# Routed experts in gathered blocks of 128 pairs instead of over all tokens

### What does this kernel compute?

```python
def _experts(x_flat, Wg, Wu, Wd):
    g = jax.nn.silu(jnp.einsum('nc,eci->nei', x_flat, Wg))
    u = jnp.einsum('nc,eci->nei', x_flat, Wu)
    return jnp.einsum('nei,eic->nec', g * u, Wd)

E, K, I, S = (8, 2, 256, 1)
shared = jnp.mean(_experts(xf, sWg, sWu, sWd), axis=1)
logits = xf @ Wgate + expert_bias
probs = jax.nn.softmax(logits, axis=-1)
topk_p, topk_i = jax.lax.top_k(probs, K)
topk_p = topk_p / jnp.sum(topk_p, axis=-1, keepdims=True)
comb = jnp.sum(jax.nn.one_hot(topk_i, E, dtype=xf.dtype) * topk_p[..., None], axis=1)
routed = jnp.einsum('ne,nec->nc', comb, _experts(xf, Wg, Wu, Wd))
...
x = x + jnp.tanh(g_ffn[0]) * (x_attention + shared + routed)
```

### What was edited?

The shared expert stays as it was, in two halves of the tokens. For the routed ones the kernel now finds, on chip, where each of the 1024 pairs goes: ranks within each expert by products with triangular matrices of ones, lists of rows and shares by products with one-hot matrices. The pairs are worked in 15 blocks of up to 128: one block for each expert and 7 extra ones for experts with more than 128 pairs, whose expert number is read into a register of TensorE. The number of blocks is fixed; places without a pair read some row and add to 128 spare rows behind the output. The normalised rows are written to a table in DRAM, and a block gathers its rows with an indirect DMA, turns them, multiplies them in plain fp32 with the raw weights (rows stationary, weights moving, gate and up in one product of 512 columns), turns the hidden rows, multiplies down, scales by the share and adds to the output in DRAM with an indirect DMA that accumulates. The weights of all eight experts have a place of their own on chip (`raw`, 12 MB), and so need no split and no second buffer. The buffers of the second attention (`qb`, `kb` and others) and of the routing are laid into space that is free at the time. The output has 128 more rows, which are cut off afterwards.

```diff
-STEPS = E + 1
 GU = 2 * KC * I
 WE = GU + IC * C
+EXTRA = 7
+BLOCKS = E + EXTRA
+ORDER = (2, 3, 4, 5, 6, 7, 0, 1)
+QS, FS = TT, 6
...
+        sp.wait_ge(a.row_ready, TT)
+        sp.dma_start(w2[:], w_ln2.partition_broadcast(P)).then_inc(angles_in, 16)
         sp.wait_ge(rope_added, 4)
         sp.dma_start(wo_raw, w_wo).then_inc(wo_in, 16)
-        for n in range(STEPS):
-            if n == 0:
-                sp.wait_ge(rope_added, G + 1)
-                sp.wait_ge(kr_ready, 1)
-            elif n == 1:
-                sp.wait_ge(b.pv_done, NSTEPS)
-            else:
-                sp.wait_ge(gu_rest, n - 1)
-            sp.dma_start(gu_raw[n % 2], w_experts[n, :, 0:GU]).then_inc(gu_in[n % 2], 16)
-            if n >= 2:
-                sp.wait_ge(d_rest, n - 1)
-            sp.dma_start(d_raw[n % 2], w_experts[n, :, GU:WE]).then_inc(d_in[n % 2], 16)
-        for t in range(TT):
-            sp.wait_ge(added, TT * (STEPS - 1) + t + 1)
-            sp.dma_start(out[:, t], x_tok[:, t]).then_inc(stored, 16)
+        sp.wait_ge(rope_added, G + 1)
+        sp.wait_ge(kr_ready, 1)
+        sp.dma_start(gu_raw, w_shared[:, 0:GU]).then_inc(gu_in, 16)
+        sp.dma_start(d_raw, w_shared[:, GU:WE]).then_inc(d_in, 16)
+        def load_experts(n):
+            for e in ORDER[3 * n:3 * n + 3]:
+                sp.dma_start(raw[:, e * WE:(e + 1) * WE], w_routed[e]).then_inc(slots_in[n], 16)
+        load_experts(0)
+        sp.wait_ge(shared_rest, 1)
+        sp.dma_start(home[:, 0:CONSTS], routing).then_inc(angles_in, 16)
+        sp.wait_ge(b.score_sum, HG * NSTEPS)
+        load_experts(1)
+        sp.wait_ge(down_sum, TT)
+        for i in range(TT):
+            t = B_TILES[i]
+            sp.wait_ge(added, i + 1)
+            sp.dma_start(out[t * P:(t + 1) * P], x_tok[:, t]).then_inc(stored, 16)
+        load_experts(2)
         sp.wait_ge(stored, TT * 16)
+        sp.wait_ge(accumulated, BLOCKS * 16)
...
-        for n in range(STEPS):
-            pool.wait_ge(hid_main, n + 1)
-            nc.gpsimd.tensor_tensor(hT[:, n % 2, 1], hidden, hT[:, n % 2, 0].bitcast(F32),
...
+        def gather(k):
+            pool.wait_ge(gather_ready, k + 1)
+            if k >= 4:
+                pool.wait_ge(x_cols_turned, k - 3)
+            nc.gpsimd.indirect_dma_start(
+                x_rows[:, k % 4], None, rows_table,
+                bass.IndirectOffsetOnAxis(ap=gather_at[:, k:k + 1], axis=0)).then_inc(rows_in[k % 4], 16)
+        def scatter(k):
+            pool.wait_ge(scatter_ready, k + 1)
+            pool.wait_ge(block_scaled, k + 1)
+            if k:
+                pool.wait_ge(accumulated, 16 * k)
+            else:
+                pool.wait_ge(stored, 16 * TT)
+            nc.gpsimd.indirect_dma_start(
+                out, bass.IndirectOffsetOnAxis(ap=scatter_at[:, k:k + 1], axis=0), o_rows[:, k % 2], None,
+                compute_op=ALU.add).then_inc(accumulated, 16)
...
+        hidden_rest(0)
+        pool.wait_ge(value_ready, 1)
+        for c, part in ((3, high), (4, middle), (5, low)):
+            nc.gpsimd.tensor_tensor(value_at(c), value_at(0), part.unsqueeze(2).broadcast_to([P, TT * E, QS]),
+                                    ALU.mult).then_inc(value_more, 1)
+        hidden_rest(1)
+        pool.wait_ge(b.pv_done, NSTEPS)
+        for n in range(2):
+            pool.wait_ge(y_stored[n], 2 * 16)
+        for k in range(3):
+            gather(k)
+        for k in range(BLOCKS):
+            if k + 3 < BLOCKS:
+                gather(k + 3)
+            scatter(k)
...
+            act.dma_start(rows_table[t * P:(t + 1) * P], normed[:, i % 2]).then_inc(y_stored[i % 2], 16)
...
+        def shared_silu(half):
+            at = SHARED_HALVES[half]
+            act.wait_ge(gate_sum, half + 1)
+            nc.scalar.activation(silu[:, :, at], half_bank(2 * half), ACT.Silu).then_inc(silu_done, 1)
+        def shared_main(half):
+            at = SHARED_HALVES[half]
+            act.wait_ge(hidden_done, half + 1)
+            act.wait_ge(b.proj_sum, TT)
+            nc.scalar.activation(hT[:, 0, :, at], hidden[:, :, at], ACT.Copy).then_inc(hid_main, 1)
+        def block_columns(k):
+            act.wait_ge(x_cols_turned, k + 1)
+            if k >= 2:
+                act.wait_ge(up_sum, k + 1)
+            nc.scalar.activation(x_cols[:, k % 2], chunks(bank[4 + k % 2]), ACT.Copy).then_inc(x_cols_moved, 1)
+        def block_gate(k):
+            act.wait_ge(up_sum, k + 3)
+            if k >= 2:
+                act.wait_ge(hidden_done, k + 1)
+            nc.scalar.activation(act_x[:, k % 2], bank[2 + k % 2][:, 0:I], ACT.Silu).then_inc(silu_done, 1)
+        def block_output(k):
+            act.wait_ge(down_sum, TT + k + 1)
+            act.wait_ge(scatter_ready, k + 1)
+            if k >= 2:
+                act.wait_ge(accumulated, 16 * (k - 1))
+            nc.scalar.activation(o_rows[:, k % 2], bank[k % 2], ACT.Copy, scale=share_of_block(k)).then_inc(block_scaled, 1)
+        shared_silu(0)
         act.wait_ge(diff_ready, 1)
-        nc.scalar.activation(pick[:, 1], pick[:, 0], ACT.Exp).then_inc(diff_exp, 1)
-        for n in range(STEPS):
-            if 1 <= n < STEPS - 1:
-                gu_main_of(n + 1)
-            if n:
-                d_main_of(n)
-            act.wait_ge(gate_sum, n + 1)
-            if n:
-                act.wait_ge(hidden_done, n)
-            nc.scalar.activation(silu, banks[:, 0:IC, :], ACT.Silu).then_inc(silu_done, 1)
-            act.wait_ge(hidden_done, n + 1)
-            if n >= 2:
-                act.wait_ge(down_sum, TT * (n - 1))
-            nc.scalar.activation(hT[:, n % 2, 0], hidden, ACT.Copy).then_inc(hid_main, 1)
+        nc.scalar.activation(pick[:, 1], pick[:, 0], ACT.Tanh, scale=0.5).then_inc(diff_tanh, 1)
+        shared_main(0)
+        shared_silu(1)
+        shared_main(1)
+        block_columns(0)
+        for k in range(BLOCKS):
+            block_gate(k)
+            if k + 1 < BLOCKS:
+                block_columns(k + 1)
+            if k:
+                block_output(k - 1)
+        block_output(BLOCKS - 1)
...
+        def find_slots(n):
+            e = ORDER[n]
+            nc.vector.tensor_tensor(is_slot[:, e], slots.unsqueeze(1).broadcast_to([P, TT, P]),
+                                    spot.rearrange("p (t e) -> p t e", t=TT)[:, :, e:e + 1].broadcast_to([P, TT, P]),
+                                    ALU.is_equal).then_inc(slot_ready, 1)
+        def lists_of(n):
+            e = ORDER[n]
+            dve.wait_ge(list_sum, n + 1)
+            list_ = listed[:, e].rearrange("p (q c) -> p q c", q=QS)
+            step(nc.vector.tensor_copy(listed[:, e], bank[LIST_BANK][:, e * QS * FS:(e + 1) * QS * FS]))
+            steps_done()
+            nc.vector.tensor_tensor(gather_at[:, n:n + 1], list_[:, 0, 1:2], list_[:, 0, 2:3], ALU.add).then_inc(gather_ready, 1)
+            step(nc.vector.tensor_tensor(field[:, 0, e], list_[:, :, 1], list_[:, :, 2], ALU.add))
+            step(nc.vector.tensor_reduce(field[:, 2, e], list_[:, :, 3:6], AX_X, ALU.add))
+            steps_done()
+            step(nc.vector.scalar_tensor_tensor(out=field[:, 1, e], in0=list_[:, :, 0], scalar=less_dummy, in1=field[:, 0, e],
+                                                op0=ALU.mult, op1=ALU.add))
+            steps_done()
+            nc.vector.tensor_scalar(scatter_at[:, n:n + 1], field[:, 1, e, 0:1], own_dummy, None,
+                                    ALU.add).then_inc(scatter_ready, 1)
+        def block_hidden_of(k):
+            dve.wait_ge(silu_done, k + 3)
+            if k >= 2:
+                dve.wait_ge(block_turned, k - 1)
+            nc.vector.tensor_tensor(hid_x[:, k % 2], bank[2 + k % 2][:, I:2 * I], act_x[:, k % 2], ALU.mult).then_inc(hidden_done, 1)
+        def block_move(k):
+            dve.wait_ge(block_turned, k + 1)
+            if k >= 2:
+                dve.wait_ge(down_sum, TT + k - 1)
+            nc.vector.tensor_copy(hidT_x[:, k % 2], bank[6][:, 0:I]).then_inc(block_moved, 1)
...
+        dve.wait_ge(b.turned, HG * NSTEPS)
+        steps_done()
+        find_slots(0)
+        nc.vector.tensor_copy(counts, bank[RANK_BANK][:, TT * E:TT * E + E]).then_inc(rank_read, 1)
+        shared_hidden(1)
+        find_slots(1)
+        dve.wait_ge(shared_rest, 2)
+        lists_of(0)
+        add_shared(0)
+        add_shared(1)
+        find_slots(2)
+        lists_of(1)
+        add_shared(2)
+        add_shared(3)
+        lists_of(2)
+        for k in range(BLOCKS):
+            if k + 3 < E:
+                find_slots(k + 3)
+            block_hidden_of(k)
+            block_move(k)
+            if k + 3 < E:
+                lists_of(k + 3)
+            if k == 1:
+                extra_places()
+            if k + 3 == E:
+                extra_lists()
...
+        def logits(i):
+            t = B_TILES[i]
+            pe.wait_ge(b.row_rest, max(i + 1, 2))
+            if i == 2:
```

(205 more changed lines are left out.)

376 lines of the change are left out of this document (222 added, 154 removed).

### Where does the old version spend its time?

The page is one execution under the profiler, slowest core; times in us unless marked ns, Lnnn a source line. Parts: engine busy times, 40 slices in busy tenths (PEclk is TensorE's granted clock), DMA queues, the critical chain, the costliest instruction groups (busy, mean ns, idle before and its releaser), DMA issues.

```text
span 408.9 us, 7761 instructions; the slowest of 8 cores (405.0 to 408.9 us)
## 1 busy us (share of the span) xinstructions
PE 387.7 (95%) x3232; PEld 305.7 (75%) x3232; DVE 227.8 (56%) x417; ACT 189.3 (46%) x426; POOL 124.2 (30%) x89
## 2 busy tenths in 40 slices
PE   1799999999999999999999999899999999999996
PEld 1688767667676998676776768788888888888885
DVE  0681188888886432386757455665372453533524
ACT  1533499687784115477666552363133231431220
POOL 2248360191823026259625010022021120220210
PEclk9899999999999999999999989999999999999999
DMA  7992050000000000303000004334404304100002
GB/s 174 327 241 82 0 172 38 2 2 2 2 4 0 3 1 2 103 10 147 3 1 3 2 2 147 163 104 154 154 2 154 117 38 154 35 18 0 0 2 103
DMA packets 5555, 27.26 MB, mean 67 GB/s; under 512 B 848, under 2 KB 848, under 8 KB 3472
## 3 DMA queue, kind: packets, MB, share of 16 engines
q1 hardware_dynamic: 5184, 25.97, 18.8%
q0 software_dynamic: 336, 0.79, 1.0%
HBM read 25.71 MB, written 1.05 MB: 65 GB/s over the span
## 4 chain that ended last, share of the span: by engine, by line
PE 81%; ACT 10%; DVE 5%; DMA 2%; POOL 1%; issue 1%
PE banks L85 51%; PE banks L1013 7%; PE banks L1041 6%; ACT prob L510 4%; PE banks L1060 4%; ACT probT L505 3%; PE banks L1207 3%; PE banks L1025 2%; PE banks L1033 2%; PE banks L1210 2%; DMA stage<-in_ctx 2%; PE banks L1048 1%; PE banks L1213 1%; POOL oT L377 1%; PE banks L961 1%
## 5 line engine op out<-in xcount | busy, mean ns | idle before, releaser
L85 PE MATMUL banks<-oT,arena 128*128 128x512 f32 (+1 forms) x480 | 100.8, 368 | 0.7 <-ACT prob L641 0.7
L85 PEld LDWEIGHTS banks<-oT,arena 128*128 128x128 f32 x480 | 83.8, 188 | 16.1 <-issue 1.1
L694 DVE TENSOR_REDUCE neg_max<-banks 128x1 f32<-128x512 f32 (+3 forms) x128 | 71.5, 581 | 40.3 <-PE banks L1060 22.7
L510 ACT ACTIVATE prob<-banks,neg_max 128x512 f32<-128x512 f32 (+3 forms) x128 | 77.6, 614 | 8.8 <-DVE neg_max L694 8.5
L444 POOL TENSOR_TENSOR xT<-prob,xT 128x1024 fp32r<-128x1024 f32 x9 | 21.7, 2409 | 120.9 <-ACT xT L645 120.9
L1013 PEld LDWEIGHTS banks<-ident,prob 128*128 128x128 f32 x416 | 44.7, 141 | 17.3 <-ACT prob L510 7.7
L1013 PE MATMUL banks<-ident,prob 128*128 128x128 f32 x416 | 55.8, 280 | 1.1 <-ACT prob L510 0.2
L505 ACT ACTIVATE probT<-banks 128x512 f32<-128x512 f32 (+3 forms) x64 | 33.4, 522 | 37.2 <-PE banks L1013 37.1
L85 PE MATMUL banks<-arena,xT 128*128 128x512 f32 x216 | 50.3, 389 | 0.0
L85 PEld LDWEIGHTS banks<-arena,xT 128*128 128x128 f32 x216 | 40.5, 188 | 8.4
L85 PE MATMUL banks<-xT,arena 128*128 128x256 f32 (+1 forms) x276 | 42.4, 309 | 0.0
(11 more groups left out here) (146 smaller groups left out, 436.7 us busy)
## 6 DMA issues: line engine op xcount, KB each, us to landing
stage<-in_experts SPq DMA_DIRECT2D x5, 1024.0 KB, 5.8
v<-in_experts SPq DMA_DIRECT2D x4, 1024.0 KB, 5.8
sums<-in_experts SPq DMA_DIRECT2D x5, 512.0 KB, 3.8
stage<-in_Wq SPq DMA_DIRECT2D x2, 1024.0 KB, 5.8
prob<-in_experts SPq DMA_DIRECT2D x4, 512.0 KB, 3.7
stage<-in_ctx SPq DMA_DIRECT2D x1, 1024.0 KB, 7.4
prob<-in_W_k SPq DMA_DIRECT2D x2, 512.0 KB, 10.2
v<-in_W_v SPq DMA_DIRECT2D x1, 1024.0 KB, 14.1
```

What stands on the lines that cost most here:

```text
L85: last = pe.matmul(out, stationary(a, k), moving(b, k), start=(n == 0), stop=(n == 3 * len(chunks) - 1))
L510: nc.scalar.activation(prob[:, n % 2, h, 0:width], at[:, 0:width], ACT.Exp, bias=neg_max[:, n % 2, h:h + 1], accum_out=exp_sum[:, t, head_ ...
L694: nc.vector.tensor_reduce(neg_max[:, n % 2, h:h + 1], at[:, 0:width], AX_X, ALU.max, negate=True).then_inc(s.max_done, 1)
```

### How fast was the old version?

| what | value |
|---|---|
| time, median of 3 runs | 410.98 us (410.45 to 412.83) |
| the profiled execution's own time | 410.69 us |
| its span on the slowest core | 408.9 us |
| spans of the eight cores | 405.0 to 408.9 us |
| TensorE matmul busy | 387.7 us (95%) |
| VectorE, ScalarE, GpSimd busy | 227.8, 189.3, 124.2 us |
| share of TensorE in the chain that ended last | 81% |
| DMA, mean over the span | 67 GB/s |

### What was expected?

TensorE was taken to bound the replaced stage; first block at 284 us, 94 us for 15 blocks and a 7 us tail sum to 385 us of span, about 387 us timed, 8 times in 10 between 373 and 412.

### Faster or slower?

New time over old: 0.958, so faster.

The changed kernel takes 393.86 us (median of 4 runs, 391.9 to 396.06), the kernel before beside it 411.08 us: a ratio of 0.958, 95% interval 0.953 to 0.963, so it is 17 us faster. The profiled execution took 393.06 us, its span is 391.3 us on core 0; the other cores took 385.3 to 390.4 us. TensorE is busy 354.7 us where it was 387.7 us.

What follows compares the result with a forecast made beforehand.

Steps and rivals of the forecast that it cites:

- TensorE bounds the stage and its old work leaves the path: Replaced routed stage: TensorE runs 136.26 us without a pause; 576 routed expert products of 0.227 us, 131 us, leave the path.
- A block at 6.3 us, worked out from plain products of 0.85 us: Each routed block: six 512-column products 5.1 us plus six transposes 0.8 us, 5.9 us, said as 6.3 us.
- 0.4 us set aside for lists and register loads: Each routed block: small lists and register loads lift the estimate from 5.9 us to 6.3 us.
- silu, product and copies hide behind the neighbour's products: Routed blocks: one block's silu, product and copies are short beside its neighbour's products and hide; no size given.
- 15 blocks, 94 us: Routed stage: 15 blocks stand in place of the routed experts' products and take 94 us in all.
- a row gather takes perhaps 4 us: Serial route to the first block, after logits, picks, ranks, slots and lists: the row gather takes perhaps 4 us.
- raw weights "arrive in time": Routed blocks' weight loads: 1 MB lands in 5.8 us, and one block uses 1.5 MB in over 6 us.
- The route to the first block, 284 us: Ahead of the blocks: shared down products move up to about 275 us, routing is serial, first block's products at 284 us.
- A tail of 7 us: Behind the last block: scaling, a scattered store and its landing; plain 256 KB store lands in 2.0 us, scattered put at 7.
- The strongest way to the other side: a gather and a scatter taking 8.5 us per block: Blocks: serial scatter-adds with gathers between at 8.5 us give 128 us for 15, end near 420 us; slower 0.16 overall.

### Why was the prediction right, and which terms were off?

The kernel became faster because TensorE has less to do in the routed part. Before, the eight experts took 576 products of 0.227 us, 131 us without a pause. Now 15 blocks of 5.81 us take 87 us. With four blocks left out the kernel took 370.34 us instead of 393.86 us, 5.88 us for each, so a block's 5.8 to 5.9 us is what reaches the end. That TensorE sets this price shows a run in which every scatter-add went to a region of its own without waiting for the one before: the blocks still followed each other every 5.84 us (5.88 us with the serial adds), and TensorE was busy 69.3 to 70.0 of 70 us on every core. Of the 43.6 us that this frees, 26.0 us are given back, and 17.6 us of span remain (408.9 to 391.3 us):

- The first block starts at 283.0 us, where the shared expert's last product ended by the old pace at 274.9 us (405.7 less 130.8): 8.1 us.
- The blocks take 97.1 us instead of 15 x 5.81: 9.9 us, of which 6.4 us lie before the fourth block and 2.3 us behind the start of the fifteenth.
- From TensorE's last product to the end 11.2 us instead of 3.2 us: 8.0 us.

**TensorE bounds the stage and its old work leaves the path.** Right, though in the new stage by a small margin, as said below.

**A block at 6.3 us, worked out from plain products of 0.85 us.** The product was right (0.86 us), the block is cheaper: 5.81 us undisturbed, 5.88 us on the median core with all its small work, so the 0.4 us set aside for lists and register loads were too much. That silu, product and copies hide behind the neighbour's products was right too: TensorE is busy 69.43 of 70 us from 305 to 375 us.

**15 blocks, 94 us.** Measured 97.1 us. That the sum is only 3 us off is luck in part, as two errors cancel: the pace was taken too high, by 7 us for 15 blocks, and 9.9 us of stalls were left out, most of them at the beginning. The fourth block starts 23.8 us after the first on core 0, three blocks' work being 17.4 us. The step that failed is that a row gather takes perhaps 4 us and that raw weights "arrive in time" without cost. They do arrive in time, but their load of 3 MB is issued at 283.0 us beside the first gathers, and the gather issued at 283.1 us lands after 14.2 us. With these two loads held until three gathers had landed, the same gather took 4.6 us at most and the first three blocks 18.2 us instead of 23.4 us (medians), which shows about 5 us of the term. The time of the whole kernel with it, 392.9 and 394.9 us, does not stand clear of the spread between executions (391.9 to 396.1 us), so it is not shown that the kernel becomes faster without this stall. The Trainium skill, "DMA: Bandwidth & Descriptors", section "SWDGE vs HWDGE vs iDMA", states that each DMA engine serves the queues of the two kinds of DMA in turn; the trace agrees in so far as a gather from GpSimd's queue was slow beside loads from SyncE's queue, with 14.2 us for a quarter of a megabyte.

**The route to the first block, 284 us.** Measured 283.0 us on core 0, 279.6 to 286.1 us over the cores; right as a sum. It held a cost that was not foreseen: behind the first 24 router products of 8 columns the granted clock falls from 1.00 to 0.50, from 2.4 to 1.2 GHz, and stays there from about 261 to 271 us, while TensorE is busy all the time. With the same products 256 columns wide the clock stayed at 1.00 and the first gather left 2.1 us earlier. The Trainium skill, "TensorE: Matmul & The Clock Gate", section "Part 1: The HAM clock gate", states that a gate sets the clock to 1.2 or 2.4 GHz by how busy the engine has been. The two levels agree with the trace; the reason for the fall is not to be read from the profile's busy time, which is 2.00 of 2.00 us just ahead of it, and the same with the wide products.

**A tail of 7 us.** Of the three terms of the sum this was the most under-sized: 11.2 us on core 0, 10.5 us on the median core. The scatter of the last block was sized as if it stood alone. It waits for the add of the block before (issued at 379.1, landing at 383.8 us), and so the lag of the serial adds is paid at the end. With every add in a region of its own, and no waits among them, the time behind TensorE's last product was 7.9 us and the kernel took 390.0 and 389.8 us. That is 0.9 us above the size that the prediction had.

**The strongest way to the other side: a gather and a scatter taking 8.5 us per block.** It did not come, but it was nearer than its size says. Three limits stand within 0.3 us of each other. TensorE has 5.81 us of work. The serial adds need 5.6 us: with blocks lightened by 1.72 us (half of the gate and up sum left out) and gathers issued one block earlier the adds followed each other every 5.6 us and the kernel took 393.8 us; the same with each add in a region of its own took 378.4 us. And GpSimd, which issues a gather only behind the scatter of an earlier block, makes a ring of 11.05 us or more for two blocks: with light blocks and the adds apart, but the gathers in their old order, the kernel took 388.5 us, 10 us more than with each gather issued one block earlier. Light blocks alone gained nothing (396.0 us); a part of that may be the granted clock, 0.91 to 0.99 in the stage where it had been 1.00. So in this kernel TensorE ends last by a small margin, and taking work off it would not be paid.

Together: the forecast was 385 us of span (284 + 94 + 7), measured were 283.0 + 97.1 + 11.2 = 391.3 us. The direction and the mechanism were right, the gain of 24 us came out as 17 us. Of the 6.3 us of span between, 4.2 us are the tail with the lag of the serial adds, 3.1 us the blocks, where the stalls outweigh a pace taken too high, and the first block came 1 us early.

### What carries over to other kernels?

When dense work is replaced by gathered blocks, price the block on every engine and on the ring through the issuing queue, not only on the engine that was the limit: here three limits lay between 5.5 and 5.8 us, and lightening one alone gave nothing. Size the first gathers with the traffic that is in flight when they are issued, and hold back bulk loads that are not needed for another 30 us; here that took away the stall, though no gain in the time of the kernel was shown. Where writes are chained one behind the other, add their lag to the end of the kernel, not only the last one's landing.

### What did the runs show of the hardware?

- Behind a row of 24 products of 8 columns TensorE's granted clock fell from 1.00 to 0.50 within 2 us while the engine was busy without a gap on core 0; with the moving operand repeated by a stride of zero to 256 columns it stayed at 1.00, and a product took 0.11 to 0.13 us.
- Indirect DMAs of 128 rows of 2 KB: GpSimd spends 0.99 us on issuing a gather and 1.59 us on a scatter-add. The first gather, issued at 277.9 us with no bulk load beside it, let its transposes start at 281.7 us; the median gather landed in 5.5 us, with scatter-adds in flight, and one took 14.2 us beside 3 MB of weights. The serial scatter-adds landed in 4.7 us (median), issue included.
- A plain fp32 product of 512 columns takes 0.86 us on TensorE and leaves two records; its weight loads hide in it (from 305 to 375 us products are busy 69.4 us and weight loads 33.4 us).
